# A three-layer graph network: sparse gathers limited to three on their way, and node groups of five laid out 125 to a tile in the preparation

## The diff under test

The groups of 5 nodes are numbered through, 2500 in all, in 20 tiles of 125; `src` is gathered for the first 16 tiles alone, those with dense nodes. So the preparation has 20 + 20 + 16 gathers. The mean of x and its subtraction are placed behind the comparison of the rows in the vector engine's stream. ScalarE has two passes over x instead of three between the scaled values and the halves; its relu is part of them and of the copies of the transposed values. The reciprocal counts are stored in node order and copied, DRAM to DRAM, into the block order. In each layer a sparse gather goes out when the one three before it has landed, with three semaphores for each of two buffers, and the held positions are gone.

```diff
-GROUPS = BLOCK // G
+NG = N // G
+NT = NG // LO
...
-PARTS = ((0, 13), (13, 22), (22, 26))
+PARTS = ((0, 8), (8, 12), (12, 16))
...
-PACED = (3, 7, 10, 14)
+ON_WAY = 3
...
                 sp.wait_ge(cnt_ok, 1)
-                sp.dma_start(rcnt_d.rearrange("o (b g f) -> (o g) b f", g=GROUPS, f=G), cnt[:, :, :]).then_inc(cnt_stored, 16)
+                sp.dma_start(rcnt_n.rearrange("o (t p f) -> (o p) t f", p=LO, f=G), cnt[:, :, :]).then_inc(cnt_stored, 16)
                 sp.wait_ge(cnt_stored, 16)
+                blocks = rcnt_d.rearrange("o (b c) -> (o b) c", c=BLOCK)
+                sp.dma_start(blocks[:, 0:DB], rcnt_n[:, 0:DENSE].rearrange("o (b c) -> (o b) c", c=DB)).then_inc(cnt_stored, 16)
+                sp.dma_start(blocks[SKEW:NB - 1, DB:BLOCK], rcnt_n[:, DENSE:N].rearrange("o (b c) -> (o b) c", c=LO)).then_inc(cnt_stored, 16)
+                sp.wait_ge(cnt_stored, 48)
...
                 pool.wait_ge(row_ok, 1)
-                for t in range(NB):
+                for t in range(NT):
...
                 act.wait_ge(varied, 1)
                 nc.scalar.activation(stat[:, 1, :], stat[:, 1, :], ACT.Sqrt).then_inc(rooted, 1)
-                act.wait_ge(scaled_ok, 1)
-                nc.scalar.activation(Y[:, :, :], Y[:, :, :], ACT.Relu).then_inc(normed, 1)
                 act.wait_ge(normed, 1)
-                nc.scalar.activation(H[0][:, :, 0:D], Y[:, :, :], ACT.Copy).then_inc(act_step, 1)
+                nc.scalar.activation(H[0][:, :, 0:D], Y[:, :, :], ACT.Relu, scale=1.0 / LOW_SCALE).then_inc(act_step, 1)
                 act.wait_ge(act_step, 1)
                 nc.scalar.activation(X[:, :, :], H[0][:, :, 0:D], ACT.Copy, scale=LOW_SCALE).then_inc(halved, 1)
                 for t in range(NB):
                     act.wait_ge(h_turned, t + 1)
                     if t >= HT_SLOTS:
                         act.wait_ge(h_stored[t % HT_SLOTS], 16 * (t // HT_SLOTS))
-                    nc.scalar.copy(hT_sb[t % HT_SLOTS], ps_build[t % 2][0:D, 0, 0:BLOCK]).then_inc(h_copied, 1)
-                for n, (first, last) in enumerate(fives(0, NB)):
+                    nc.scalar.activation(hT_sb[t % HT_SLOTS], ps_build[t % 2][0:D, 0, 0:BLOCK], ACT.Relu,
+                                         scale=1.0 / LOW_SCALE).then_inc(h_copied, 1)
...
-                dve.wait_ge(limits_ok, 6)
+                dve.wait_ge(limits_ok, 4)
                 nc.vector.tensor_copy(limit[:, :], limit_i[:, :]).then_inc(dve_step, 1)
-                nc.vector.tensor_copy(group[:, :], group_i[:, :]).then_inc(dve_step, 1)
+                nc.vector.tensor_copy(turn[:, :, :], turn_i[:, :, :]).then_inc(dve_step, 1)
                 count[0] += 2
-                step(nc.vector.tensor_copy(limit2[:, :], limit2_i[:, :]))
-                nc.vector.tensor_scalar(least[:, :], limit2[0:1, :], float(SP_FIRST - (DENSE - SKEW * LO - DB)), None, ALU.add).then_inc(dve_step, 1)
-                nc.vector.tensor_scalar(group[:, :], group[:, :], DG - 0.5, None, ALU.is_ge).then_inc(dve_step, 1)
-                count[0] += 2
-                dve.wait_ge(dve_step, count[0])
-                step(nc.vector.tensor_tensor(limit2[:, :], limit2[:, :], limit[:, :], ALU.subtract))
-                step(nc.vector.scalar_tensor_tensor(limit[:, :], limit2[:, :], group[:, 0:1], limit[:, :], ALU.mult, ALU.add))
-
-                step(nc.vector.tensor_scalar(limit2[:, 0:SKEW], limit[:, 0:SKEW], -1.0, float(FAR), ALU.mult, ALU.add))
-                step(nc.vector.scalar_tensor_tensor(limit[:, 0:SKEW], limit2[:, 0:SKEW], group[:, 0:1], limit[:, 0:SKEW], ALU.mult, ALU.add))
                 dve.wait_ge(ld_heads, 16)
                 nc.vector.tensor_copy(heads_f[:, :], heads_i[:, :]).then_inc(heads_f_ok, 1)
                 dve.wait_ge(heads_f_ok, 1)
                 for k in range(HEADS):
-                    nc.vector.tensor_scalar(under[k], lim[:, :, :].rearrange("p t g -> p (t g)"), heads_f[:, k:k + 1], None,
+                    nc.vector.tensor_scalar(under[k], lim, heads_f[:, k:k + 1], None,
                                             ALU.is_gt).then_inc(under_ok, 1)
-                dve.wait_ge(ld_x, 16)
-                m = stat[:, 0, :]
-                step(nc.vector.tensor_reduce(m, X[:, :, :], AX.X, ALU.add))
                 dve.wait_ge(heads_ps, 1)
-                step(nc.vector.tensor_scalar(row_f[:, :], ps_turn[0:GROUPS, 0:NB], -1.0, 0.0, ALU.add, ALU.max))
+                step(nc.vector.tensor_scalar(row_f[:, :], ps_turn[0:LO, 0:NT], -1.0, 0.0, ALU.add, ALU.max))
                 nc.vector.tensor_copy(row_i[:, :], row_f[:, :]).then_inc(row_ok, 1)
-                step(nc.vector.tensor_scalar(m, m, 1.0 / D, None, ALU.mult))
-                nc.vector.tensor_tensor(Y[:, :, :], X[:, :, :], m.unsqueeze(2).broadcast_to((LO, HI, D)),
-                                        ALU.subtract).then_inc(centred, 1)
-                for t in range(NB):
+                for t in range(NT):
                     dve.wait_ge(row_in[t % ROW_SLOTS], 16 * (t // ROW_SLOTS + 1))
                     nc.vector.tensor_scalar(below[:, 0:ROW], rows[:, t % ROW_SLOTS, :], limit[:, t:t + 1], 0.0, ALU.is_lt, ALU.add,
                                             accum_out=begin_f[:, t:t + 1]).then_inc(row_used, 1)
...
                 step(nc.vector.scalar_tensor_tensor(begin_f[:, :], row_f[:, :], float(ROW), begin_f[:, :], ALU.mult, ALU.add))
                 step(nc.vector.tensor_scalar(begin_f[:, :], begin_f[:, :], float(E - P), None, ALU.min))
                 nc.vector.tensor_copy(begin_i[:, :], begin_f[:, :]).then_inc(begin_ok, 1)
+                dve.wait_ge(ld_x, 16)
+                m = stat[:, 0, :]
+                step(nc.vector.tensor_reduce(m, X[:, :, :], AX.X, ALU.add))
+                step(nc.vector.tensor_scalar(m, m, 1.0 / D, None, ALU.mult))
+                nc.vector.tensor_tensor(Y[:, :, :], X[:, :, :], m.unsqueeze(2).broadcast_to((LO, HI, D)),
+                                        ALU.subtract).then_inc(centred, 1)
                 dve.wait_ge(squared, 1)
...
                 dve.wait_ge(rooted, 1)
                 step(nc.vector.reciprocal(v, v))
-                nc.vector.tensor_tensor(Y[:, :, :], Y[:, :, :], v.unsqueeze(2).broadcast_to((LO, HI, D)), ALU.mult).then_inc(scaled_ok, 1)
+                step(nc.vector.tensor_scalar(v, v, LOW_SCALE, None, ALU.mult))
+                nc.vector.tensor_tensor(Y[:, :, :], Y[:, :, :], v.unsqueeze(2).broadcast_to((LO, HI, D)), ALU.mult).then_inc(normed, 1)
...
-                step(nc.vector.scalar_tensor_tensor(H[0][:, :, D:2 * D], Y[:, :, :], LOW_SCALE, X[:, :, :], ALU.mult, ALU.subtract))
+                step(nc.vector.scalar_tensor_tensor(H[0][:, :, D:2 * D], Y[:, :, :], 0.0, X[:, :, :], ALU.max, ALU.subtract))
...
-                self.gath = [pool_dma_sem(f"gath{layer}_{i}") for i in range(2)]
+                self.gath = [[pool_dma_sem(f"gath{layer}_{i}_{k}") for k in range(ON_WAY)] for i in range(2)]
...
-        def gather_pool(pool, nd, l, G2, pace):
-
+        def of_sem(k):
+
+            return len(range(k, SR, ON_WAY))
+
+        def gather_pool(pool, nd, l, G2):
+
+
+            def landed(g, r):
+
+                return nd.gath[g % 2][r % ON_WAY], 16 * (of_sem(r % ON_WAY) * (g // 2) + r // ON_WAY + 1)
 
             nc.gpsimd.memset(S_sp[:, :], 0.0).then_inc(nd.gzero, 1)
             for g in range(GC):
                 if g >= 2:
                     pool.wait_ge(nd.gsummed, g - 1)
                 for r in range(SR):
-                    if r in PACED:
-                        pool.wait_ge(*pace(g, PACED.index(r)))
+                    if r >= ON_WAY:
+                        pool.wait_ge(*landed(g, r - ON_WAY))
+                    elif g >= 1:
+                        pool.wait_ge(*landed(g - 1, r - ON_WAY + SR))
                     nc.gpsimd.indirect_dma_start(
                         out=G2[g % 2][:, 2 * D * r:2 * D * (r + 1)], out_offset=None, in_=h_tab[l][:, :],
-                        in_offset=bass.IndirectOffsetOnAxis(ap=gidx[:, SR * g + r:SR * g + r + 1], axis=0)).then_inc(nd.gath[g % 2], 16)
-            pool.wait_ge(nd.gath[0], 16 * SR * ((GC + 1) // 2))
-            pool.wait_ge(nd.gath[1], 16 * SR * (GC // 2))
+                        in_offset=bass.IndirectOffsetOnAxis(ap=gidx[:, SR * g + r:SR * g + r + 1], axis=0)).then_inc(landed(g, r)[0], 16)
+            for k in range(ON_WAY):
+                pool.wait_ge(nd.gath[0][k], 16 * of_sem(k) * ((GC + 1) // 2))
+                pool.wait_ge(nd.gath[1][k], 16 * of_sem(k) * (GC // 2))
...
-            more = [(nd.gath[slot], (m + par) * (16 * SR))]
+            more = [(nd.gath[slot][k], (m + par) * (16 * of_sem(k))) for k in range(ON_WAY)]
...
-                gather_pool(pool, nd, 0, G2, lambda g, k: (built, g * UNITS + (k + 1) * PER_GROUP))
+                gather_pool(pool, nd, 0, G2)
...
-                    gather_pool(pool, nd, l, G2, lambda g, k: (consumed[k], g + 1))
```

(73 more changed lines are left out.)

40 lines of the change are left out of this document (19 added, 21 removed).

## The program it belongs to

```python
h = jnp.maximum(_layernorm(x), 0.0)
for i in range(3):                       # relu after the first two
    summed = segment_sum(h[src], dst, N)
    agg = summed / jnp.maximum(cnt, 1.0)[:, None]
    h = agg @ Wl[i] + h @ Wr[i] + b[i]
x = x + h
h = jnp.maximum(_layernorm(x), 0.0)
agg = segment_sum(edge_attr, dst, N) / jnp.maximum(cnt, 1.0)[:, None]
y = relu(jnp.concatenate([agg, h], -1) @ W0 + b0)
x = x + relu(y @ W1 + b1) @ W2 + b2
```

## Baseline

| | before |
|---|---|
| median of 3 runs | 2530.78 us (2527.55 to 2532.74) |
| profiled execution | 2532.74 us, its span 2528.2 us |
| TensorE matmul busy | 2124.9 us, 84% |
| VectorE busy | 1491.6 us, 59% |
| ScalarE busy | 898.9 us, 36% |
| GpSimd busy | 1409.3 us, 56% |
| DMA queue of GpSimd (software dynamic) | 45.62 MB, 7.4% of 16 engines |
| gathers from `h_tab`, x1173, busy on GpSimd | 461.5 + 422.5 + 379.7 us |

### One profiled run, no edit

How to read it: one execution, slowest core, us unless ns; L and a number is a source line. 1 busy time by engine, 2 the same in 40 slices (tenths; PEclk the granted TensorE clock), 3 DMA queues, 4 the chain that set the end, 5 groups by cost and what they waited for, 6 DMA issues and landing times. The chain is left out here.

```text
span 2528.2 us, 44594 instructions
## 1 busy us (share of the span) xinstructions
PE 2124.9 (84%) x14899; PEld 1407.7 (56%) x14899; DVE 1491.6 (59%) x2462; ACT 898.9 (36%) x1109; POOL 1409.3 (56%) x1276
## 2 busy tenths in 40 slices
PE   1036999888888889779889989899799999999998
PEld 1024666666666666546556656566456555655564
DVE  3577888888888888334444344434455555555542
ACT  1324666666666667312122112222222222222211
POOL 2785676666666650266666665660566666666630
PEclk9965999999999999879899988889899999999998
DMA  4351555555555555668788877789787787778873
GB/s 81 81 122 50 212 202 194 188 186 188 187 185 185 187 187 202 244 204 268 246 264 259 262 238 242 252 257 298 221 258 241 250 251 243 251 245 252 259 221 111
DMA packets 233378, 535.59 MB, mean 212 GB/s; under 512 B 130043, under 2 KB 150792, under 8 KB 233280
## 3 DMA queue, kind: packets, MB, share of 16 engines
q1 hardware_dynamic: 175768, 434.30, 51.4%
q0 software_dynamic: 42112, 45.62, 7.4%
q10 hardware_dynamic: 15400, 54.41, 7.1%
HBM read 386.80 MB, written 147.38 MB: 211 GB/s over the span
## 5 line engine op out<-in xcount | busy, mean ns | idle before, releaser
L1189 PE MATMUL ps_S<-A,H 125*128 125x375 fp8e4 x5200 | 953.5, 335 | 73.6 <-issue 58.0
L1189 PEld LDWEIGHTS ps_S<-A,H 125*128 125x128 f16 x5200 | 511.4, 101 | 452.2 <-issue 189.2
L585 POOL DMA_INDIRECT A1S<-h_tab,gidx x391 | 461.5, 1180 | 258.9 <-PE ps_build L844 146.8
L585 POOL DMA_INDIRECT low<-h_tab,gidx x408 | 422.5, 1036 | 242.7 <-issue 105.2
L585 POOL DMA_INDIRECT col<-h_tab,gidx x374 | 379.7, 1015 | 243.7 <-PE ps_S L1189 94.9
L844 PE MATMUL ps_build<-onehot_c,onehot_l 128*128 128x255 fp8e5 x1950 | 327.5, 277 | 82.3 <-ACT A L877 30.7
L877 ACT ACTIVATE A<-ps_build 128x765 uint16<-128x765 f32 x260 | 254.8, 1027 | 142.8 <-PE ps_build L844 129.4
L877 ACT ACTIVATE A1S<-ps_build 128x765 uint16<-128x765 f32 x260 | 255.2, 1028 | 139.2 <-PE ps_build L844 114.9
L844 PEld LDWEIGHTS ps_build<-onehot_c,onehot_l 128*128 128x128 fp8e5 x1950 | 180.3, 98 | 200.4 <-issue 134.9
L852 PE MATMUL ps_S<-A,H 125*128 125x375 fp8e4 x1300 | 262.5, 323 | 2.9 <-issue 2.9
L852 PE MATMUL ps_S<-A1S,H 125*128 125x375 fp8e4 x1300 | 258.0, 322 | 5.7 <-DVE A1S L961 4.1
(11 more groups left out here) (199 smaller groups left out, 2272.2 us busy)
## 6 DMA issues: line engine op xcount, KB each, us to landing
A<-matrix SPq DMA_DIRECT2D x260, 937.5 KB
matrix<-A SPq DMA_DIRECT2D x65, 937.5 KB
matrix<-A1S SPq DMA_DIRECT2D x65, 937.5 KB
edges<-in_edge_attr ACTq DMA_DIRECT2D x100, 476.0 KB
rcb<-rcnt_d SPq DMA_DIRECT2D x78, 250.0 KB
hT_in<-h_T SPq DMA_DIRECT2D x66, 125.0 KB
low<-h_tab,gidx POOLq DMA_INDIRECT x408
A1S<-h_tab,gidx POOLq DMA_INDIRECT x391
```

The source lines that it names most:

```text
L585: nc.gpsimd.indirect_dma_start(out=G2[g % 2][:, 2 * D * r:2 * D * (r + 1)], out_offset=None, in_=h_tab[l][:, :], in_offset=bass.IndirectOf ...
L1189: last = nc.tensor.matmul(ps_S[bank][:, 0:DB], H[l % 2][:, tile_of(h), :], counts(A0[:, :], h), start=h == 0, stop=h == HI - 1)
```

## Timing with the edit

The kernel now needs 6.9% more time.

The changed kernel took 2716.51 us (median of 12 runs, 2683.25 to 2751.22) against 2531.52 us (2525.41 to 2542.3, 12 runs) for the kernel before, 185 us longer by the medians. The ratio, 1.0693 with a 95% interval of 1.0659 to 1.0727, goes by the seven of its 12 runs that count as fast (2683.25 to 2718.07 us), and the profiled execution is one of the five slower ones. That execution took 2729.57 us, its span is 2725.3 us (197 us over that of before), and the granted TensorE clock was 0.897 on the mean, against 0.937 before.

What follows compares the result with a forecast made beforehand. It took the preparation's vector engine and GpSimd chain as on the path, and the layers' gathers as near their limit. Preparation 30 + 7 + 10 - 4, about 43 us off, less 5 us charged in the layers: 2493 us, range 2465 to 2585.

Steps and rivals of the forecast that it cites:

- The preparation: Before the layers, vector engine and GpSimd alternating on one chain: about 43 us off, all of it on the path.
- Row numbers 30 us earlier: Preparation: nothing of x stands before the row numbers, so they come near 16 us instead of 46.6, 30 us earlier.
- Fewer row gathers: Preparation, between row numbers and begins: 20 row gathers instead of 26, worth 6 to 9 us of 44.9.
- the gathers behind them: Preparation, behind the begins: 52 gathers become 36, 30 us of GpSimd; 10 counted, as the vector engine becomes the longer chain.
- an added DMA hop and shared queues: Preparation: one more hop for the counts, and gathers sharing queues with the load of x, give back 3 to 5 us.
- The layers: Sparse gathers, three on the way: latency under about 5.0 us costs nothing; near that limit, so 5 us charged.
- The strongest rival: Two later layers: 5.6 us latency under load, 1.87 us a gather, 74 us lost in each, about 2636 us; slower 0.28.

## Looking back

### Why the prediction was wrong

**The cause.** The limit of three gathers on their way costs more than the new preparation gives. Held positions are the four gathers of each 17 at which GpSimd waited for TensorE's progress in the kernel before. With them kept and no limit, the changed kernel took 2495.6 us (ratio 0.9877 to the kernel before); with the same held positions and the limit of three, 2744.7 us (ratio 1.0857). The limit is the only difference: 249 us. Taking the held positions away beside the limit, which is the change as made, gives 2716.5 us (ratio 1.0693), no more than with them, so the loss of the held positions explains nothing of the 185 us. Removing them does harm only where nothing else holds the gathers back: with neither, 3146.9 us.

**The preparation** was forecast at 43 us off and gave 37.3. Row numbers 30 us earlier: measured 30.05. Fewer row gathers, 6 to 9 us: 6.7. For the gathers behind them I counted 10 us, less 4 for an added DMA hop and shared queues, so 6: the stretch behind the begins gave 0.5. The vector engine is the longer chain from there on and no longer waits for these gathers at all, so their number was worth nothing more.

**The layers** were forecast at 5 us lost and lost 234 in the profiled execution. This is the step that failed: I took one middle latency of a gather, 4.4 us from the preparation, divided it by three (1.47 us), and compared it with the 1.68 us that layer 1 needs. The preparation was not lightly loaded, as the prediction had it: its DMA share was 0.61 and 0.47 where most of those gathers ran (120 to 150 and 150 to 175 us of the kernel before). The middle latency was not far off all the same. By the steps of the semaphores that the profile recorded, the changed kernel's gathers took 4.3 us in the median and 4.5 on the mean in layer 1 (371 of 391 gathers show such steps), and 5.0 and 4.7 in layer 2; as some steps are missing, the true figures can be somewhat higher. What the division by three leaves out:

- Latencies go with the load, and quick ones give nothing back. In layer 1 the median was 2.2 us where the DMA engines were busy for under 0.3 of the 3 us behind the start, and 6.4 us where it was 0.9 or more. 43% took under 3.75 us and 41% over 5.0; but however quickly its forerunners land, a gather takes GpSimd 1.25 us (0.95 busy and 0.30 to the next), so what the late ones lose is not won back. Where the limit held a gather, the one it waited for had taken 6.4 us on the mean in layer 1 and 6.0 in layer 2.
- Landing is not yet the next start: the held gather began 0.26 us behind the last recorded step, in the median.

An estimate from these rows, which replays the recorded latencies in order (the median for the 20 and 1 gathers that show none) with three slots, that floor and the 0.26 us, gives 1.81 us a gather in layer 1 and 1.86 in layer 2, where the mean latencies divided by three give 1.50 and 1.56.

Measured were 1.91 and 1.89 us a gather, against 1.63 and 1.65 with held positions and no limit. GpSimd was idle 229 and 261 us in the two layers until an own gather had landed. The layer's length follows: against the kernel with held positions and no limit, 391 gathers times 0.28 us is 109 us for 91 measured in layer 1, and times 0.24 us is 93 for 69 in layer 2, as a few tens of microseconds were slack. TensorE, which before had each group of 17 landed 16 to 28 us ahead of its use, was idle 94 and 82 us for gathers.

**The strongest rival** that the prediction named had the right outcome: a latency of 5.6 us under load, so a gather each 1.87 us and 74 us lost in each of two layers (148 together; measured 91 + 65 = 156 against the kernel before). Over all gathers the mean latency was below its 5.6 us, and those that the limit waited for were above it, at 6.4 and 6.0 us. So a single latency gave the right rate in part by luck. Its total, 2636 us, lacks layer 0.

**Layer 0** was in no term and lost 78 us. The limit costs there too: with the held positions kept, adding it took the layer from 865.7 to 951.2 us. With the limit in layer 0 alone, and the held positions in the others, the kernel took 2567.8 us (2544.8 to 2595.9), 72 more than without it. TensorE waits for no gather there. What grew is TensorE's idle time with nothing recorded as awaited: ahead of the weight loads for the matrix it was 134.9 us before, 143.8 with held positions and no limit, and 185.0 in the changed kernel. Such idle time is also what unbroken runs of gathers bring. Two kernels with neither limit nor held positions and equal pauses of GpSimd show it: with four short pauses in each 17 gathers 2602.9 us, with one long pause 3118.7 us. But that such runs account for layer 0's 78 us is not shown. Stretches of gathers over 10 us long, with no idle time over 0.6 us between two, add up to 221 us of layer 0 in the changed kernel and 123 us with held positions and no limit, yet to 194 us in the kernel before, whose layer 0 took 857.2 us. How the limit brings the loss of layer 0 stays open.

### What to carry to other kernels

A limit on transfers under way has a rate of its own: slots divided by latency plus the delay from landing to the next issue, and with a floor per issue the longest latencies weigh more than the mean. Compare it with what the consumer needs from the distribution of latencies in that stage, never from one middle value of another. Holding an issuing engine at points of its consumer's progress, several in each group, costs little here and also breaks up long runs of issues; before such waits are taken out, ask what else keeps the queue from running free.

### What the hardware showed unexpectedly

- Indirect DMAs issued by GpSimd back to back, each 1.25 us, can nearly stop TensorE after about 9 to 13 us: with neither limit nor held positions, 6.8 to 7.2 matmul starts a microsecond in layer 2 fell to 0.8 to 1.0, with nothing recorded as awaited. The granted clock was 1.00 at the start of the stop and 0.50 behind it. The onset differs: in layers 0 and 1 of that kernel the rate was 7.8 and 4.5 at 9 to 12 us and fell to 2.3 and 1.2 at 15 to 18 us. Length alone is not the whole condition: with held positions and no limit, layer 2 has 22 unbroken stretches of 12 to 14 us, and TensorE started 8.1 matmuls a microsecond at 9 to 12 us of them and 7.3 behind that. Why instructions of another engine come so seldom stays open; no run separated the sequencers from memory or semaphores.
- Short rests prevent it. The same number of gathers with a 1.7 us rest about every four of them had 6.3, 5.6 and 6.0 matmul starts a microsecond over layers 0, 1 and 2, against 5.3, 5.0 and 4.4 without the rests; with the same rests in one lump for each 17 gathers the kernel took 3118.7 us, against 3146.9 without them.
- The latency of a small gather goes with the load of the DMA engines: in layer 1 of the changed kernel 2.2 us in the median at a share under 0.3 and 6.4 us at 0.9 or more. From the last recorded step of the semaphore to the start of the gather that waited for it GpSimd took 0.26 us.
- In the new preparation GpSimd needs 1.20 us for most gathers. Three that it began at 64.21, 84.79 and 102.69 us took 6.70, 7.02 and 7.66 us, and each ended 1.0 to 1.5 us behind one of the vector engine's 6.8 us operations over 125x6400 that read two inputs (`TENSOR_TENSOR`, `SCALAR_TENSOR_TENSOR`). During its reductions of the same size (at 55.91 and 75.44) gathers kept to 1.20 us.
